# Loading the bucket numbers of attention's additions at two places of a step

### Which function is being tuned?

```python
def _gat_forward(x, W, a_l, a_r, edge):
    row, col = (edge[0], edge[1])
    h = (x @ W).reshape(n, NHEAD, OUT_F)
    hl = jnp.sum(a_l * h, axis=-1)
    hr = jnp.sum(a_r * h, axis=-1)
    e = jax.nn.leaky_relu(hl[row] + hr[col], negative_slope=ALPHA)
    e_max = jax.ops.segment_max(e, row, num_segments=n)
    ee = jnp.exp(e - e_max[row])
    denom = jax.ops.segment_sum(ee, row, num_segments=n)
    att = ee / denom[row]
    msg = att[:, :, None] * h[col]
    out_h = jax.ops.segment_sum(msg, row, num_segments=n)
    return out_h.reshape(n, NHEAD * OUT_F)
...
x = x + _L0_gnn_ref(_layernorm(x, axis=-1), edge_index, ...)
x = x + _L0_ffn_ref(...)
x = x + _L1_gnn_ref(...)
x = x + _L1_ffn_ref(...)
```

### Which lines change?

Before, `rescale` loads the number of pair 0, and each of the four `add` bodies loads that of its own pair, just ahead of its operation: five loads a step. After it, `find_first` loads that of pair 0 once, between `hots` and `score`, and `find_rest` loads those of pairs 1, 2 and 3 one after the other, between `locate` and the addition of pair 1; `rescale` and `add` use the addresses kept in `place`. The operations themselves, their order and their waits stay.

```diff
--- before.py
+++ after.py
@@ -1038,19 +1038,28 @@
                 dve.wait_ge(scoring, 2 * o + 2)
                 dve.tensor_tensor(sc[:, k % 2, 2], sc[:, k % 2, 1], seen[:, :, 4:8], ALU.subtract).then_inc(scored, 1)
 
-            def here(o, j):
+            place = {}
+
+            def find(o, j):
                 b = dve.value_load(c.buc_s[0:1, bass.ds(o * ODD + j, 1)], min_val=0, max_val=TILES - 1)
-                return c.acc[:, bass.ds(b * (HEADS * W), HEADS * W)]
+                place[j] = c.acc[:, bass.ds(b * (HEADS * W), HEADS * W)]
+
+            def find_first(o, k, turn):
+                find(o, 0)
+
+            def find_rest(o, k, turn):
+                for j in range(1, ODD):
+                    find(o, j)
 
             def rescale(o, k, turn):
                 dve.wait_ge(fallen, o + 1)
                 dve.wait_ge(added, o * ODD + 2)
-                at = here(o, 0).rearrange("p (h w) -> p h w", w=W)
+                at = place[0].rearrange("p (h w) -> p h w", w=W)
                 dve.tensor_tensor(at, at, fall[:, k, 1, :].unsqueeze(2).broadcast_to([P, HEADS, W]), ALU.mult
                                   ).then_inc(rescaled, 1)
 
             def add(o, k, j):
-                at = here(o, j)
+                at = place[j]
                 if j == 0:
                     dve.wait_ge(rescaled, o + 1)
                 dve.wait_ge(scattered, o * ODD + j + 2 * ODD + 1)
@@ -1058,10 +1067,10 @@
                 dve.tensor_tensor(at, at, ps_sum[:, j % 2, 0:HEADS * W], ALU.add).then_inc(added, 1)
 
             pair = lambda body, j: lambda o, k, turn: body(o, k, j)
-            stepped(dve, [(1, pair(reduce_pair, 0)), (2, hots), (2, score), (1, pair(reduce_pair, 1)),
-                          (3, rescale), (3, pair(add, 0)), (1, pair(reduce_pair, 2)), (1, locate), (3, pair(add, 1)),
-                          (1, pair(reduce_pair, 3)), (1, follow), (3, pair(add, 2)), (3, pair(add, 3))],
-                    OCTS, ROWS)
+            stepped(dve, [(1, pair(reduce_pair, 0)), (2, hots), (3, find_first), (2, score), (1, pair(reduce_pair, 1)),
+                          (3, rescale), (3, pair(add, 0)), (1, pair(reduce_pair, 2)), (1, locate), (3, find_rest),
+                          (3, pair(add, 1)), (1, pair(reduce_pair, 3)), (1, follow), (3, pair(add, 2)),
+                          (3, pair(add, 3))], OCTS, ROWS)
             dve.wait_ge(added, PAIRS + 2)
```

### What did one profiled run look like?

One profiled execution on the slowest core, in us unless ns is written; L12 is line 12 of the kernel. 1 busy time (PEld: TensorE's weight loads), 2 busy tenths in 40 slices (PEclk: granted clock), 3 DMA queues, 4 the chain that ended last, 5 costly groups with the idle time before them and its releaser, 6 DMA issues. The chain is left out here.

```text
span 6757.3 us, 99518 instructions
## 1 busy us (share of the span) xinstructions
PE 4399.1 (65%) x18579; PEld 2900.1 (43%) x18579; DVE 3860.3 (57%) x9359; ACT 1992.2 (29%) x6721; POOL 3655.5 (54%) x3556
## 2 busy tenths in 40 slices
PE   2369996677777776597255555576556555526991
PEld 1125553555555555465133433345444433424660
DVE  7999998688888887433544444332444444540005
ACT  0018885477777775121000000031000000001221
POOL 0378886366666663276477777602777777011004
PEclk9799998799999998699688777688666677658995
DMA  2000001444444446321433333402333334232213
GB/s 102 0 1 1 1 1 37 123 113 113 112 112 113 113 111 109 103 62 48 152 102 102 103 103 103 91 0 69 102 103 102 102 102 98 84 117 98 76 57 120
DMA packets 451025, 567.89 MB, mean 84 GB/s; under 512 B 198910, under 2 KB 346494, under 8 KB 450710
## 3 DMA queue, kind: packets, MB, share of 16 engines
q0 software_dynamic: 154144, 359.82, 20.1%
q1 hardware_dynamic: 245769, 155.79, 8.0%
q10 hardware_dynamic: 51052, 51.61, 2.2%
HBM read 474.21 MB, written 99.17 MB: 85 GB/s over the span
## 5 line engine op out<-in xcount | busy, mean ns | idle before, releaser
L773 POOL DMA_INDIRECT conv_sent<-t_x,conv_few x1664 | 1621.9, 975 | 655.7 <-issue 462.6
L1521 PE MATMUL conv_sum<-conv_sent,conv_oh 128*128 128x256 f32 x3328 | 1225.0, 532 | 1065.0 <-DMA conv_sent<-t_x,conv_few 670.3
L1521 PEld LDWEIGHTS conv_sum<-conv_sent,conv_oh 128*128 128x128 f32 x3328 | 842.9, 265 | 1446.4 <-DVE acc_conv L1540 999.4
L1540 DVE TENSOR_TENSOR acc_conv<-acc_conv,conv_sum 128x256 f32 x1664 | 701.2, 421 | 1182.8 <-PE conv_sum L1521 831.2
L861 POOL DMA_INDIRECT attend_rows<-t_h,attend_few x880 | 861.3, 979 | 482.3 <-issue 254.0
L961 ACT ACTIVATE attend_wr<-attend_rows,attend_wr 128x64 f32<-128x64 f32 x3520 | 863.3, 333 | 3.6
L271 POOL DMA_INDIRECT slots_dst<-sort_few x544 | 705.1, 1296 | 181.6 <-issue 156.0
L787 ACT COPY conv_few<-idx_d 128x4 int32 (+1 forms) x416 | 80.5, 193 | 2073.6 <-DMA conv_sent<-t_x,conv_few 2073.6
L509 PE MATMUL sort_acc<-sort_hot,sort_l 128*128 128x440 f16 x3128 | 647.1, 348 | 0.0
L921 PE MATMUL attend_ps_sum<-attend_wr,attend_oh 128*128 128x260 f32 x1760 | 540.3, 435 | 89.0 <-DVE acc_heads L1058 89.0
L992 DVE TENSOR_REDUCE attend_pmax<-attend_ps_max 128x4 f32<-128x1024 f32 x440 | 536.8, 1220 | 4.0 <-PE attend_ps_max L898 2.1
(11 more groups left out here) (434 smaller groups left out, 6261.3 us busy)
## 6 DMA issues: line engine op xcount, KB each, us to landing
attend_line<-locals SPq DMA_DIRECT2D x110, 256.0 KB, 3.3
conv_sent<-t_x,conv_few POOLq DMA_INDIRECT x1664, 2.7
experts_w<-in_L_ffn_w_dram SPq DMA_DIRECT2D x16, 1024.0 KB, 10.1
attend_rows<-t_h,attend_few POOLq DMA_INDIRECT x880, 2.8
slots_dst<-sort_few POOLq DMA_INDIRECT x544
slots_in<-zeros SPq DMA_DIRECT2D x1, 8192.0 KB
experts_x<-slots_in SPq DMA_DIRECT2D x8, 1024.0 KB, 5.8
slots_out<-experts_y POOLq DMA_DIRECT2D x8, 896.0 KB
```

The costliest lines, as they stand in the source:

```text
L773: pool.indirect_dma_start(out=ring[:, QUAD * h + k, :], out_offset=None, in_=table[:, :], in_offset=bass.IndirectOffsetOnAxis(ap=few[:, h, ...
L1521: pe.matmul(ps_sum[:, QUAD * (k % 2) + m, 0:D], oh[:, QUAD * k + m, :], sent[:, QUAD * k + m, :], start=True, stop=True).then_inc(scattere ...
L1540: dve.tensor_tensor(here, here, ps_sum[:, QUAD * (k % 2) + m, 0:D], ALU.add).then_inc(added, 1)
```

### What were the times without the change?

| | |
|---|---|
| median of 3 runs | 6759.43 us (6755.68 to 6767.75) |
| profiled execution | 6759.09 us, its span 6757.3 us |
| mean granted TensorE clock | 0.827 |
| busy over the span | PE 4399.1, VectorE 3860.3, GpSimd 3655.5, ScalarE 1992.2 us |
| attention, 1300 to 2662 us | PE busy 1061.57, VectorE 1096.89, ScalarE 1001.61, GpSimd 842.72 us of 1362.00; granted clock 0.91 |

### What did the forecast say?

VectorE was taken to set the pace of attention. About 155 us gained from gaps, less 66 us paid back behind locate, gave net about 90 us: 6670 us, between 6595 and 6740.

### What happened to the run time?

Change in run time: -1.1%.

| | before | after |
|---|---|---|
| median | 6758.66 us | 6688.36 us |
| lowest to highest | 6755.68 to 6767.75 us | 6682.54 to 6694.29 us |
| profiled execution: time, span | 6759.09, 6757.3 us | 6686.1, 6684.3 us |
| mean granted TensorE clock | 0.827 | 0.832 |

The time after is 0.9894 of the time before, with a 95% interval of 0.9877 to 0.9911: 70 us less.

A forecast was written before the change was run, and what follows sets the result against it.

The forecast's parts named there:

- VectorE sets the pace, and the loads stand in its way: In attention, VectorE is busy 1096.9 of 1362 us; 180.5 us is idle time in front of the additions.
- About 155 us gained from the gaps: In front of three of a step's four additions, 177.5 us of gaps lose their loads; about 155 us gained.
- the remainder: Idle time staying in those three gaps: some 12 us for dependent pairs, 10 us for register arithmetic.
- The load behind hots is free: In each step, the one load placed behind hots (1.22 us) should cost nothing.
- The three loads behind locate expose 0.6 us a step, 66 us: Loads need 2.1 to 2.9 us, reduction and locate cover 1.80; with 0.6 us exposed, 66 us are paid back.
- The strongest way to the other side: Behind locate, 0.67 us cover 2.9 us of loads; 2.2 us a step exposed against 1.4 gained; slower: chance 0.07.
- The other engines have room: In an attention step of about 12.4 us, ScalarE is busy 9.1 us and GpSimd 7.7 us.

### Why was the prediction right, and which terms were off?

**The main cause.** Attention became 76 us shorter because VectorE no longer stands idle in front of three of the four additions of a step while its instruction queue loads their addresses: 135.4 us of idle time went from there (19.7, 77.3 and 38.4 us). It is 76 us and not 135 because the three loads that now stand together behind locate occupy the queue longer than the operations already handed over last, and 58.7 us of idle time appeared in front of the second addition. The runs show both halves. With one of the three moved away, behind hots, the second gap went and the kernel took 6642.8 us instead of 6688.4; with one load more in that place it took 6753.5 us, 0.68 us more in each step. That a step has four loads instead of five is not the cause: with four loads, three of them left where they had been, the kernel took 6742.0 us.

**VectorE sets the pace, and the loads stand in its way.** Right. Without any load, and with every addition going to bucket 0 instead of its own, the kernel took 6625.9 us, against 6759.2 us before.

**About 155 us gained from the gaps.** Right in kind, too large by 20 us: it was 135.4 us. The step that was off is the remainder, set at 22 us (12 us for dependent pairs, 10 us for register arithmetic). It was 44.7 us: 13.4, 10.1 and 21.2 us in front of the first, third and fourth addition. Without loads and addresses from registers the third and the fourth keep 8.0 us; with two loads behind hots and two behind locate they keep 30.0 us. So the short register instructions cost some 22 us, not 10. Another 6.5 us were four waits for TensorE. The trace of before had shown the size already: the forecast took its 0.035 us for a dependent pair from one without such a register instruction, while two other short operations of VectorE that have one stood idle for 0.14 and 0.25 us each (the last numbers below are us over 110 steps):

```profile
L1008 DVE SCALAR_TENSOR_TENSOR attend_hlm<-attend_sums 128x20 f32 (+1 forms) x110 | 19.8, 180 | 15.8
...
L1012 DVE TENSOR_TENSOR attend_fall<-attend_hlm 128x4 f32 (+1 forms) x110 | 18.2, 166 | 27.2 <-DVE attend_hlm L1008 26.8
```

**The load behind hots is free.** Right within 5 us: with it alone moved, the wait of the first addition fell from 32.3 to 10.5 us, the other three gaps together grew by 4.6 us, and 100 steps of attention became 18 us shorter.

**The three loads behind locate expose 0.6 us a step, 66 us.** Right in kind and nearly in size: 58.7 us, 0.53 us a step. Both numbers under it were off. A load occupies the queue for 0.71 us, not up to 0.96, which held the issue of the addition as well. And the cover is longer than the 1.80 us that were counted from the start of the reduction. The queue is free again when the first addition starts. In one step of the kernel after the change, from its records (start and end in us):

```
2002.30-2002.72  VectorE: first addition (it waited for the rescaling)
2002.31-2002.35  queue: register instruction of the reduction
2002.64-2003.86  VectorE: reduction
2002.63-2002.93  queue: load of pair 1
2003.33-2003.64  queue: load of pair 2
2003.78-2004.52  VectorE: locate
2004.05-2004.34  queue: load of pair 3
2004.60-2004.62  queue: check of its bounds
2004.85-2005.27  VectorE: second addition
```

From 2002.30 VectorE has work until 2004.52, 2.22 us; the queue needs until 2004.85, 2.55 us. The gap is the difference of 0.33 us; in 99 of the 100 steps from 4 to 104 it lies between 0.32 and 0.51 us. The three loads take 2.09 us of the queue's 2.55 us. The other 0.46 us, short instructions and the issue, were left out of the forecast, and the cover was counted 0.42 us too short. The two nearly cancel, so that 0.6 us came this near is in part luck.

**The strongest way to the other side, loads that begin only when locate runs (6845 us).** It did not come: the first load starts at 2002.63 us, 1.15 us before locate.

**The other engines have room.** Right in the loop, with less to spare than busy times say, and wrong at its end. From step 4 to step 104 a step became 0.80 us shorter, which in 110 steps would be 88 us, about the 90 us forecast. GpSimd was counted with its busy time, 7.7 us of a step. But 2.3 us a step of "issue" stand between its gathers as well, so its room was what it waited for ScalarE: 2.2 us a step before the change, 0.5 us after it. Waits of GpSimd from step 4 to step 104, before (1343 to 2575 us) and then after (1341 to 2493 us):

```profile
POOL attend_rows L861 <- issue: 226.7, 701, 1.7
POOL attend_rows L861 <- ACT attend_wr L961: 221.8, 100, 2.4
```

```profile
POOL attend_rows L861 <- issue: 249.7, 743, 1.7
POOL attend_rows L861 <- ACT attend_wr L961: 53.1, 58, 2.2
```

The five steps from 104 to 109 became longer, 67.8 us against 63.9. There the DMA engines are nearly full. After the change, 2470 to 2540 us (queue of the gathers: packets, MB, share of the 16 engines):

```profile
q0 software_dynamic: 1902, 5.42, 90.2%
```

The same stretch of before, and then 2546 to 2616 us of before, where its own last steps lie:

```profile
q0 software_dynamic: 2169, 6.15, 31.6%
```

```profile
q0 software_dynamic: 1861, 5.32, 86.9%
```

The stretch of full DMA engines is there before the change as well; a faster VectorE only comes to it earlier and waits more in it. After the change, TensorE waits there for a gather, and an addition for TensorE:

```profile
2528.47 0.60 PE L891 MATMUL attend_ps_key<-ident,attend_rows 128*28 128x128 bf16 x4 [5.75 <-DMA attend_rows<-t_h,attend_few]
...
2531.34 0.43 DVE L1067 TENSOR_TENSOR acc_heads<-acc_heads,attend_ps_sum 128x260 f32 x1 [4.20 <-PE attend_ps_sum L921]
```

These five steps cost 3.9 us more instead of 4.0 us less, some 8 us of the forecast.

**The time.** 6670 us were forecast, 89 us less than before; 6688 us were measured, 70 us less. Of the difference, 12 us lie in attention: 20 us too much from the gaps, against 7 us less paid back. The 8 us of the last steps are a part of these 12 us and do not come on top. The other 6 us are not shown to be an effect of the change. What follows attention took 4094.0 us before and 4097.6 us after, and between 4091.9 and 4104.8 us in the four further kernels, though the program is the same there; the rest lies within the 12 us that the runs of one kernel differ by.

### What carries over to other kernels?

A load of a register from memory is invisible in busy times. It shows as "issue" in front of the operation behind it (85.7 us here), or as a wait for the engine's own operation ahead (59.5 and 32.3 us here), which alone would look like a dependence. Look for such waits, then read the queue's own records to see how long the load with its address arithmetic takes (0.71 us here), and place loads so that each stretch of queue work is shorter than the operations already handed over. Spread them rather than gather them: behind a reduction and locate, two loads were free, the third cost 0.53 us and the fourth 0.65 us a step. Count an engine's room with the issue between its operations and not by its busy time alone. Check the last steps of a loop apart from the rest: here they had another limit.

### What did the runs show of the hardware?

An open wait held VectorE's queue, although operations that wait for nothing were handed over ahead of time. In the step whose records stand above, the first addition waited for the rescaling, and the next queue instruction began at 2002.31 us, 0.01 us after that addition had started and 1.28 us after the queue instruction ahead of it had ended at 2001.03; behind it the queue passed the reduction and locate, which waited for nothing but the operations ahead of them, and began the arithmetic of the first load at 2002.53 us, 1.25 us before locate started. In all of the 100 steps from 4 to 104 the next queue instruction began 0.01 to 0.03 us after the first addition had started, and never before it; behind four other operations that carry a wait of their own (L1002, L1004, L1036, L1039) it was 0.01 to 0.02 us each time. The Trainium skill ("Perfetto Trace Analysis", section "DVE / Act Engine Instruction") describes an instruction as pushed into a wait queue, after which the sequencer is ready to decode the next. The loads that run during the reduction and locate agree with it; the 1.28 us behind an addition with an open wait do not, and here the measurement decides. Why the queue stands still then was not tried.

The last steps of attention keep the 16 DMA engines three times as busy per byte: 5.42 MB of gathers at 90.2% of 70 us, against 6.15 MB at 31.6% in the same stretch of the kernel before. Counted from the inputs, 416 of the 440 pairs hold edges, so the last six of the 110 steps gather only padding, whose indices all name one row. That the single row is the reason is argued from this and was not tried. The faster the loop, the longer the five steps from 104 to 109: 63.9 us before the change, 67.8 us after it, 78.0 us with two loads behind hots and two behind locate, and 78.4 us without loads. This is where two and two loads lost most of the 13 us by which they missed the 6630 us expected of them.
